# Seven groups of the last output projection begun ahead of the last P.V, and the last block stored in f32 by SyncE

## The edit

The eight O groups of the last block get one bank each (4, 5, 7, 0, 1, 2, 3, 6). At step `O_EARLY`, two steps ahead of the last P.V, TensorE does matmuls 0 to 6 of groups 0 to 6. Behind the join of pair 7 it does matmul 7 of these groups, and then group 7 as a whole (its bank, 6, is that of P.V). VectorE writes the sums of the last block in f32 to the memory of `xr` and `xk`, and SyncE's queue stores them, f32 to f32, two groups at a time; GpSimd's queue no longer stores the last block. (`group_step` gets an argument that it doesn't use.)

```diff
@@ -59,7 +59,7 @@
     return out
 
 
-def group_step(k, n):
+def group_step(b, k, n):
 
     return k if k < 14 else 14 + 50 * (k - 14) // (n - 14)
 
@@ -72,7 +72,7 @@
     _g = stage_groups(_b)
     for _k in range(len(_g)):
         DENSE.append(_g[_k])
-        STEP.append(64 * _b + group_step(_k, len(_g)))
+        STEP.append(64 * _b + group_step(_b, _k, len(_g)))
 END = 64 * NBLK + LAG[3] + DUR + 1
 for _g in EPI:
     DENSE.append(_g)
@@ -104,6 +104,8 @@
 
 
 def dense_bank(n):
+    if STEP[n] == END:
+        return (4, 5, 7, 0, 1, 2, 3, 6)[DENSE[n][2]]
     ring = RING[STEP[n] // 64 % NJ] if 0 <= STEP[n] < END else (7, 4, 5)
     return ring[n % len(ring)]
 
@@ -276,6 +278,10 @@
 
 SPREAD_AT = [[S for S in range(16 * NBLK) if rec_step(S // 16, S % 16) + (1 if S // 16 % NJ == 3 else 0) == g]
              for g in range(END)]
+
+
+
+O_EARLY = pv_start(NBLK - 1, 15) - 2
 
 
 def after(kind, b, x, d):
@@ -381,6 +387,7 @@
     d_x0 = [sem(f"d_x0{i}") for i in range(4)]
     d_res = [sem(f"d_res{i}") for i in range(4)]
     d_y = [sem(f"d_y{i}") for i in range(4)]
+    d_last = sem("d_last")
     d_mu, d_map, d_sw, d_dup = (sem("d_" + n) for n in ("mu", "map", "sw", "dup"))
     p_d, p_qk, p_pv = (sem("p_" + n) for n in ("d", "qk", "pv"))
     v_init, v_d, v_max, v_rec, v_ev, v_mix, v_msq = (
@@ -516,7 +523,12 @@
             if STEP[LAST_OF[i - NSLOT]] >= END:
                 load(i)
         for i in range(4):
-            e.wait_ge(d_y[i], 16 * NBLK)
+            e.wait_ge(v_d, V_D[NUM[("O", NBLK - 1, 2 * i + 1)]])
+            e.dma_start(out=y_h[BSEQ - 1, NJ - 1, 2 * i:2 * i + 2].rearrange("c p t -> p c t"),
+                        in_=xst[i // 2][:, 2 * (i % 2):2 * (i % 2) + 2, :]).then_inc(d_last, 16)
+        for i in range(4):
+            e.wait_ge(d_y[i], 16 * (NBLK - 1))
+        e.wait_ge(d_last, 64)
 
 
     def gpsimd(e):
@@ -695,9 +707,8 @@
                     if 0 <= fb < NBLK and after("G", fb, 2 * i + 1, 1) == g:
                         res(fb, i)
         for i in range(4):
-            y_store(NBLK - 1, i)
-        for i in range(4):
-            e.wait_ge(d_y[i], 16 * NBLK)
+            e.wait_ge(d_y[i], 16 * (NBLK - 1))
+        e.wait_ge(d_last, 64)
 
 
     def tensor(e):
@@ -844,6 +855,20 @@
                     if kti == nk - 1:
                         mm.then_inc(p_pv, 1)
 
+        def last_o(x, ms):
+
+            n = NUM[("O", NBLK - 1, x)]
+            i, b = LOAD_OF[n], NBLK - 1
+            if ms[0] == 0:
+                bank_free(n)
+                if x % 2 == 0:
+                    e.wait_ge(d_w[i % NSLOT], w_val(i))
+            for m in ms:
+                mm = e.matmul(bank(BANK[n]), wb3[i % NSLOT][:, m, 128 * (x % 2):128 * (x % 2) + 128], at3[:, att_slot(b, m), :],
+                              start=m == 0, stop=m == CH - 1)
+            if ms[-1] == CH - 1:
+                mm.then_inc(p_d, 1)
+
         def ahead(g):
 
             if g + 1 < 64 * NBLK and "N" in ORDER[(g + 1) // 64 % NJ]:
@@ -879,9 +904,14 @@
                         dense(n, "AB".index(c))
             if "N" not in ORDER[b % NJ]:
                 ahead(g)
-        for n in range(len(DENSE) - len(EPI), len(DENSE)):
-            dense(n, 0)
-            dense(n, 1)
+            if g == O_EARLY:
+                att_done(NBLK - 1, 14)
+                for x in range(7):
+                    last_o(x, range(CH - 1))
+        att_done(NBLK - 1, 16)
+        for x in range(7):
+            last_o(x, range(CH - 1, CH))
+        last_o(7, range(CH))
 
 
     def vector(e):
@@ -926,7 +956,8 @@
                                        op0=OP.add, op1=OP.mult).then_inc(v_d, 1)
             else:
                 e.wait_ge(d_res[x // 2], 16 * (b + 1))
-                e.tensor_tensor(out=rt3[:, x, :], in0=src, in1=rt3[:, x, :], op=OP.add).then_inc(v_d, 1)
+                out = rt3[:, x, :] if b + 1 < NBLK else xst[x // 4][:, x % 4, :]
+                e.tensor_tensor(out=out, in0=src, in1=rt3[:, x, :], op=OP.add).then_inc(v_d, 1)
 
         def mix(b, c, which):
 

```

## What the kernel has to compute

```python
# x: 16 x 2048 x 1024 f32; 16 heads of 64, causal attention with rotary embedding
xn = _layernorm(x, axis=-1)
def _L0_attn_ref(x, W_kqv, W_o):
    ...
    probs = jax.nn.softmax(scores, axis=-1)
    out = jnp.einsum('bhqk,bhkd->bhqd', probs, V)
    out = out.transpose(0, 2, 1, 3).reshape(b, L, h * d)
    return out @ W_o.T
def _reference_tuple_inner(x, W_r, W_k, W_v, mu_r, mu_k):
    ...
    r = sigmoid(xr @ W_r.T); k_act = square(relu(xk @ W_k.T))
    out = r * (k_act @ W_v.T)
x = x + _L0_attn_ref(xn, W_kqv, W_o) + _L0_ffn_ref(xn, W_r, W_k, W_v, mu_r, mu_k)
```

## The kernel as it stood

| what | value |
| --- | --- |
| time, median of 3 runs (lowest to highest) | 1746.83 us (1741.41 to 1751.0) |
| the profiled execution's own time | 1740.04 us |
| its span, slowest core (all cores) | 1738.5 us (1709.3 to 1738.5) |
| busy, share of the span | PE 77%, DVE 60%, ACT 50%, POOL 48% |
| mean busy share of the DMA engines, last of 40 slices | 0.5, all others 0.6 or more |
| PE busy, last of 40 slices (43 us) | 0.5 |

### One profiled run, no edit

One profiled execution on the slowest core, in us unless ns is written; L12 is line 12 of the kernel. 1 busy time (PEld: TensorE's weight loads), 2 busy tenths in 40 slices (PEclk: granted clock), 3 DMA queues, 4 the chain that ended last, 5 costly groups with the idle time before them and its releaser, 6 DMA issues.

```text
span 1738.5 us, 32015 instructions; the slowest of 8 cores (1709.3 to 1738.5 us)
## 1 busy us (share of the span) xinstructions
PE 1334.5 (77%) x8954; PEld 647.9 (37%) x9092; DVE 1040.5 (60%) x1500; ACT 865.2 (50%) x1601; POOL 829.3 (48%) x983
## 2 busy tenths in 40 slices
PE   6776798888768777667779889798777787776765
PEld 2332344333333333333334344433333343343322
DVE  6532466566645678667856446546655577786662
ACT  4554354634456355567533434464434654557750
POOL 2137483757337346248323668466632653722322
PEclk8888899989989989889989999999998998898987
DMA  9999899999999999999999869999999999999995
GB/s 289 302 266 228 211 227 238 216 195 216 231 202 187 182 201 243 198 205 211 194 180 206 181 135 218 217 209 199 204 228 200 188 199 203 235 206 213 191 178 129
DMA packets 706891, 363.41 MB, mean 209 GB/s; under 512 B 626960, under 2 KB 648480, under 8 KB 706720
## 3 DMA queue, kind: packets, MB, share of 16 engines
q1 hardware_dynamic: 681664, 328.84, 90.6%
q0 software_dynamic: 25056, 32.52, 12.0%
HBM read 169.88 MB, written 31.46 MB: 116 GB/s over the span
## 4 chain that ended last, share of the span: by engine, by line
SPq 35%; PE 26%; DMA 14%; issue 10%; DVE 8%; ACT 4%; POOL 3%; DVEq 0%; ACTq 0%; POOLq 0%
SPq L468 22%; PE ps L783 15%; DMA pt<-pbuf 7%; SPq L478 4%; SPq L450 3%; PE ps L816 3%; PE ps L840 3%; DMA rr<-rb 3%; SPq L433 2%; DMA swp<-swp 2%; DMA vtok<-wall 2%; PE ps L769 2%; DVE nm L951 2%; PE ps L781 2%; ACT pbuf L1052 2%
## 5 line engine op out<-in xcount | busy, mean ns | idle before, releaser
L1052 ACT ACTIVATE pbuf<-ps,nm 128x128 bf16<-128x128 f32 (+11 forms) x384 | 366.3, 954 | 594.1 <-DVE nm L951 451.7
L951 DVE TENSOR_REDUCE nm<-ps 128x1 f32<-128x128 f32 (+11 forms) x384 | 390.1, 1019 | 339.8 <-PE ps L821 279.7
L816 PE MATMUL ps<-ktil,qdup 64*128 64x512 bf16 (+3 forms) x1280 | 251.2, 365 | 123.6 <-ACT pbuf L1057 64.0
L783 PE MATMUL ps<-xr,wbuf 128*128 128x512 bf16 x974 | 253.6, 403 | 33.8 <-ACT rt L1075 13.2
L620 POOL CAST rb<-rec 128x256 bf16<-128x256 f32 x160 | 63.7, 410 | 450.0 <-DVE rec L975 297.7
L783 PE MATMUL ps<-xn,wbuf 128*128 128x512 bf16 x730 | 210.4, 429 | 70.7 <-DVE ktil L917 31.6
L840 PE MATMUL ps<-pt,vtok 128*64 128x256 bf16 (+1 forms) x2304 | 180.1, 286 | 73.7 <-DVE rr L983 35.3
L1057 ACT ACTIVATE pbuf<-ps,nm 128x640 bf16<-128x640 f32 (+3 forms) x128 | 122.1, 954 | 157.0 <-DMA pt<-pbuf 77.1
L816 PEld LDWEIGHTS ps<-ktil,qdup 64*128 64x128 bf16 x1280 | 67.7, 94 | 330.7 <-issue 328.5
L962 DVE TENSOR_SCALAR_CACHE_REDUCE ps<-ps,nm 128x1024 f32<-128x1024 f32 x128 | 165.4, 1292 | 33.8 <-PE ps L816 20.3
L957 DVE TENSOR_REDUCE nm<-ps 128x1 f32<-128x640 f32 (+3 forms) x128 | 129.8, 1014 | 49.3 <-PE ps L816 24.6
(11 more groups left out here) (84 smaller groups left out, 1837.0 us busy)
## 6 DMA issues: line engine op xcount, KB each, us to landing
wbuf<-wtmp SPq DMA_DIRECT2D x196, 512.0 KB, 4.7
y<-rt POOLq DMA_DIRECT2D x32, 512.0 KB, 6.0
swp<-swp SPq DMA_DIRECT2D x124, 128.0 KB, 3.7
ktil<-wall SPq DMA_DIRECT2D x14, 1024.0 KB, 11.9
vtok<-wall SPq DMA_DIRECT2D x14, 1024.0 KB, 10.7
wtmp<-wbuf SPq DMA_DIRECT2D x28, 512.0 KB, 6.5
pt<-pbuf SPq DMA_TRANSPOSE x512, 5.0
rt<-x POOLq DMA_DIRECT2D x32, 256.0 KB, 8.5
```

The costliest lines, as they stand in the source:

```text
L783: mm = e.matmul(out, w3[:, m, o:o + 128], rhs, start=f, stop=l)
L816: mm = e.matmul(ps[:, co:co + N], qd4[r:r + 64, h // 2, chn % 2, 128 * t:128 * t + 128], kt4[r:r + 64, h // 2, chn, 0:N], start=True, stop ...
L951: e.tensor_reduce(out=nm[:, i:i + 1], in_=ps[:, c0:c0 + kext], axis=AX.X, op=OP.max, negate=True).then_inc(v_max, 1)
L1052: e.activation(P[:, 0:kext], ps[:, c0:c0 + kext], AF.Exp, bias=nm[:, i:i + 1], scale=1.0, accum_out=l0[:, i:i + 1]).then_inc(a_exp, 1)
```

## Measured

The kernel needs nearly the same time, 0.48% less.

| | kernel before | changed kernel |
| --- | --- | --- |
| median, lowest to highest (19 runs each) | 1743.13 us (1732.47 to 1783.53) | 1734.37 us (1725.74 to 1776.48) |
| ratio, 95% interval | 1 | 0.9952 (0.9931 to 0.9974) |
| span of the profiled execution, slowest core | 1738.5 us | 1724.7 us |

The account below looks back on a forecast made before the run. The prediction took one chain in each core's last 40 us to set the end: with early matmuls and an earlier join, the last addition ends 8.4 us earlier, the store's terms cancel, giving 1738.4 us, range 1731 to 1744.

Parts of the forecast that it names:

- 5.7 us of additions: Behind the join: eight VectorE additions of about 0.7 us, 5.7 us with their start, outlast 15 matmuls of 3.3 us.
- a last landing at 1727.5: End of the last stores: four follow at 1.4 us from one another, landing at 1727.5 against 1735.5 before.
- The 49 early matmuls fit into the gap and delay nothing: TensorE ahead of the last P.V: 49 matmuls need 10.9 us and fit into the 12 us gap.
- The rival, that the clock would stay at half through the burst: Early matmuls: clock stays 0.5, they take 21 us, last P.V 9 us late, 1749 us; chance of slower 0.04.
- The join ends 1.2 us earlier: Last P.V at full clock, about 1.8 instead of 3.44 us; transposed reciprocal at 1715.4, join ends 1717.1 instead of 1718.3.
- Behind the join eight additions bound the end, 8.4 us earlier in all: Behind the join: additions outlast the 15 matmuls; the last addition ends near 1723.3 instead of 1731.7, 8.4 us earlier.
- The store gives nothing: Last stores: SyncE's issue lacks GpSimd's half microsecond, but queueing takes that back.

## Looking back

### Why the prediction was right or wrong

The prediction was 1738.4 us, 8.4 us below the 1746.8 us then known, with a range of 1731 to 1744 and 0.50 for "within 0.5%". Measured were 1734.37 us, a ratio of 0.9952 (0.9931 to 0.9974): 0.48%, 8.4 us. That both are 8.4 us is luck: two of the terms missed in opposite directions, and a second measurement gave less (below). The main cause is that 42 of the 57 matmuls that stood behind the join (GpSimd's addition behind the last P.V) now run in a gap of TensorE, 12.3 to 13.9 us long on the eight cores, in which it waited for DMA transposes. Two numbers show it. With the early matmuls alone and the store as before, the time from the start of the last P.V to the end fell from 26.0 to 18.4 us, against 17.0 us with the whole change; with everything as in the change but those matmuls placed behind the last P.V it was 26.4 us.

Two sums of the prediction don't close, each by about half a microsecond: 5.7 us of additions behind a join at 1717.1 end at 1722.8 and not at 1723.3, and a last landing at 1727.5 instead of 1735.5 is 8.0 us earlier, not the 8.4 us that the sum has.

The steps, each against the means of eight cores:

- **The 49 early matmuls fit into the gap and delay nothing: right.** On the slowest core they took 10.73 us at a clock of 1.00 (estimated 10.9); on the others the seventh group waited up to 1.2 us for its weights, and the 49 took 11.2 to 12.7 us. The last P.V still started only when VectorE had scaled the P.V before it, which waited for a DMA, and TensorE was idle for 1.4 to 3.5 us ahead of it, where the prediction had reckoned with no idle time. The rival, that the clock would stay at half through the burst, didn't happen. From the end of the last exponential to the start of the last P.V it took 12.2 us in the changed kernel (12.7 in its second measurement), 12.2 and 11.5 us with the early matmuls alone and 12.8 us with two of the seven groups left behind the P.V. It was 12.2 us with the store alone and 12.4 us with all 49 behind, though, both with the gap empty, and 11.3 us in the one profiled execution of the kernel before. So no lengthening by the matmuls stands out from this stretch, whose cores differ by up to 5 us; one of some tenths of a microsecond isn't excluded.
- **The join ends 1.2 us earlier: too large, 0.5 us.** The P.V did run at full clock on four of the eight cores, 1.88 us, and on two more it was faster than 3 us. But the prediction took the end of the row of the transposing DMA, 1715.4 us, for its landing. That row ends when SyncE has issued it: in the changed kernel the chain of waits has the same DMA under way for 2.4 us, from 1708.95 to 1711.36, while its 1.2 us of issue ended at 1710.1. In the kernel before, a landing 2.4 us behind the issue's start at 1714.09 is 1716.5, just when TensorE finished too, at 1716.6. Two waits ended together, and a shorter P.V only uncovered the other. The clock was worth little there: on the two cores whose P.V took 3.4 us the join ended 5.1 us behind its start, on the four with 1.88 us 4.9 to 5.0. The Trainium skill, Perfetto Trace Analysis, section "Summary: the profiler window per engine type", says that for a DMA of SyncE the profiler's window covers making the descriptors and not the movement of the data; the trace agrees, by the 1.2 us between 1710.1 and 1711.36.
- **Behind the join eight additions bound the end, 8.4 us earlier in all: the size nearly right, the bound another.** From the join to the last addition it went from 13.6 to 6.1 us, 7.5 us less; with the 0.5 us of the join it is 8.1. The estimate had full clock for the 15 matmuls. They had it on two cores, where TensorE had waited 1.8 us for the join; on the six others, behind 2.2 to 3.2 us of waiting, they took 4.7 to 6.3 us. On five of these six the last addition waited for them, and yet the end of the span came no later. On a core where they took 3.4 us the additions were done 5.6 us behind the join and the span ended 6.2 us later, 11.75 in all; on a core where they took 5.1 us it was 6.1 and 5.65, 11.74 in all. The reason that the traces give is the stores: on seven of the eight cores they kept the DMA engines full without a break, for 5.4 us from the first one, so the end followed from the start of the first store and not from the last addition. Only on the core where the matmuls took 6.3 us did this transfer break off, and there it was 12.9 us from the join to the end, against 11.7 to 12.2 on the others. With two of the seven groups left behind the last P.V the first addition started 1.6 us later against the join, and the whole stretch was 1.6 us longer.
- **The store gives nothing: wrong, it gives 1.3 us.** The prediction set SyncE's faster issue against queueing and took 9.7 us, of loads at the start of the kernel beside which others ran, as the measure of a full queue. Four stores landed 3.1 us from their issue each, at about 390 GB/s; the store alone shortened the end from 26.0 to 24.7 us. SyncE began 0.08 us behind the last addition and took 0.37 us, GpSimd 0.55 and 0.72 us. The queue and the type of the sums (f32 instead of bf16) changed together, and no run separates them. The term of the join was 0.7 us too large and that of the store about 1 us too small, and that is why the sum, 8.4 against 8.95 us at the end of the kernel, came out so close.

What the time shows of it is less certain than the end of the trace. A second measurement of the changed kernel gave a ratio of 0.9992 (0.9966 to 1.0018), and both together about 0.997. The mean over the eight cores was 5.9 us less than in the kernel before. In the two other kernels that do matmuls in the gap it was 4 to 8 us less, in three measurements, and in the two that leave the gap empty it was within 1 us of the kernel before. The stretch from the last P.V to the end is 8.95 us shorter. Whether the 3 us between the two are scatter, with a standard error of 1.6 us, or are lost ahead of the last P.V stays open. The one profile of the kernel before is 0.9 us shorter than that of the changed one between the last exponential and the last P.V, but the kernels with an empty gap are as long there as the changed one.

### What to carry to other kernels

Where the last product of a kernel waits for a long chain, sum into as many PSUM banks as are free everything that doesn't need that chain, and put it in front of the wait: here it showed no cost where it fitted into the idle time, and behind the wait the same work in the same order brought nothing. Where the last stores keep the DMA engines full, look at the start of the first one: here it moved the end, and a last addition half a microsecond earlier didn't. When one term shrinks, look which other wait ended within a few tenths of a microsecond of it, and take a DMA's landing from its waiter, not from the end of its issue. For a change of half a per cent on eight cores, compare the stretch it touches in all cores' traces; the slowest core's time needs many executions.

### What the runs showed of the hardware

- What TensorE's clock did behind an idle time differed from core to core. In the changed kernel the last P.V ran at full clock (1.88 us) behind 2.39 and 2.40 us of idle time on cores 0 and 2 and behind 3.52 us on core 4, and at 0.54 of it (3.41 us) behind 2.37 us on core 1. On core 5 of it 1.4 us of waiting left the last P.V at full clock, and 3.1 us more brought the next matmuls to 1.2 GHz (0.43 us each). On core 1 the clock was full again behind 1.8 us more of waiting. The Trainium skill, TensorE: Matmul & The Clock Gate, section "What's actually happening", has the same two levels, 1.2 GHz for idle and 2.4 GHz for busy; the 0.43 and 0.22 us of a matmul of 512 columns agree.
- An isolated stretch of stores from SBUF moved 2.1 MB at some 390 GB/s from SyncE's queue (328 to 423 in slices of 0.3 us) and at about 415 from GpSimd's (core 7 with the early matmuls alone). The Trainium skill, DMA: Bandwidth & Descriptors, section "Specifications", gives 435 GB/s as the ceiling of the fabric, with which both means agree, and about 358 GB/s as a core's limit to the memory. The mean of these 5.4 us exceeded that, and the measurement decides.
- An addition of 128x512 from PSUM took 0.68 us with an f32 result and 0.68 to 0.69 us with a bf16 one, and one behind the other they started 0.6 us apart.
